# A gated cross-attention and feed-forward block, second 256 tokens: ScalarE's root moved one hi part on, pieces of the fourth weight sum released later

## The diff under test

`lo_done` counts VectorE's lo parts over both halves; 16 (`HB`) of them belong to each half, and `KH` is 8. In the second half the four pieces of S4 waited for lo parts 12, 13, 14, 15; they now wait for lo parts 12, 14, 15, 15. ScalarE's root over the next rows came after hi part 12 in both halves; in the second half it now comes after hi part 13. In the first half it stays.

```diff
             beside = [KH + NF + k for k in range(NF)] + [HB + 2 * k + 1 for k in range(NF)] + \
-                     [HB + KH + m for m in range(KH)]
+                     [HB + KH + m for m in range(KH // 2 + 1)] + [2 * HB - 2, 2 * HB - 1, 2 * HB - 1]
...
                     if halves and n == (10 if part is None else 11):
                         copy_probsT(next_c, halves)
-                    if halves and n == 12:
+                    if halves and n == (12 if part == 0 else 13):
                         root(norms, next_c, halves)
```

## The program it belongs to

```python
def reference(x, ctx, mask, g_xattn, g_ffn, ...):          # x: 2 x 1024 x 256
    x = x + tanh(g_xattn) * attention(layernorm(x), ctx, mask)
    h = layernorm(x); h = concat([h, -h], -1)
    h = relu(s0 * (h @ sign(k0))) * 2                        # to 1024
    h = relu(s1 * (h @ sign(k1))) * 2                        # to 1024
    h = s2 * (h @ sign(k2))                                  # to 256
    return x + tanh(g_ffn) * h
```

## Where the time went without the edit

| what | value |
|---|---|
| median of 3 runs | 196.12 us (196.03 to 196.58) |
| profiled execution, its own time | 196.1 us |
| its span | 194.3 us |
| TensorE (PE) busy | 188.9 us, 97% |
| VectorE (DVE) busy | 132.7 us, 68% |
| ScalarE (ACT) busy | 97.9 us, 50% |
| GpSimd (POOL) busy | 100.8 us, 52% |
| granted TensorE clock | 1.00 |
| chain that ended last | PE 93%, DVE 3%, ACT 1%, issue 1% |

### One profiled run, no edit

The page is one execution under the profiler, slowest core; times in us unless marked ns, Lnnn a source line. Parts: engine busy times, 40 slices in busy tenths (PEclk is TensorE's granted clock), DMA queues, the critical chain, the costliest instruction groups (busy, mean ns, idle before and its releaser), DMA issues.

```text
span 194.3 us, 4152 instructions
## 1 busy us (share of the span) xinstructions
PE 188.9 (97%) x1629; PEld 165.6 (85%) x1629; DVE 132.7 (68%) x328; ACT 97.9 (50%) x224; POOL 100.8 (52%) x113
## 2 busy tenths in 40 slices
PE   7999999999998999999999999999999999999994
PEld 3978888988986888998899889998898888888883
DVE  1677998768587679946985479937895177443531
ACT  4564641443605288750565289750646379604620
POOL 3577992366653447960264047950355048942640
PEclk9999999999999999999999999999999999999999
DMA  6999400000000020000000110000000110000002
GB/s 191 331 414 409 183 2 3 0 0 5 0 0 3 19 89 5 0 0 3 0 0 3 45 63 3 0 5 2 0 3 0 68 43 0 0 3 0 3 29 79
DMA packets 3907, 9.75 MB, mean 50 GB/s; under 512 B 432, under 2 KB 1328, under 8 KB 3888
## 3 DMA queue, kind: packets, MB, share of 16 engines
q1 hardware_dynamic: 3312, 8.44, 11.4%
q10 hardware_dynamic: 576, 1.05, 1.6%
HBM read 7.39 MB, written 2.10 MB: 49 GB/s over the span
## 4 chain that ended last, share of the span: by engine, by line
PE 93%; DVE 3%; ACT 1%; issue 1%; DVEq 0%
PE hid L1047 38%; PE hid L969 12%; PE aux L1100 11%; PE hid L1035 11%; PE aux L1014 4%; PE aux L892 3%; PE hid L934 3%; PE aux L915 3%; PE aux L1138 2%; PE aux L927 2%; PE hid L1108 1%; DVE x_sb L673 1%; PE aux L1108 1%; DVE xn L686 1%; PE aux L907 1%
## 5 line engine op out<-in xcount | busy, mean ns | idle before, releaser
L416 POOL TENSOR_TENSOR h_lo<-diff_T,h_hi 128x512 f16<-128x512 f32 x18 | 20.9, 1172 | 32.9 <-ACT diff_T L499 32.9
L410 POOL TENSOR_TENSOR T_lo<-diff_T,T_hi 128x512 f16<-128x512 f32 x24 | 27.0, 1158 | 9.6 <-ACT T_hi L485 9.6
L1047 PE MATMUL hid<-T_lo,S 128*128 128x256 f16 x144 | 21.6, 273 | 0.0
L1047 PE MATMUL hid<-T_hi,S 128*128 128x256 f16 x144 | 21.6, 273 | 0.0
L497 ACT ACTIVATE h_hi<-diff_T 128x512 f16<-128x512 f32 x18 | 11.3, 627 | 16.2 <-DVE diff_T L780 16.1
L1035 PE MATMUL hid<-nT_hi,W 128*128 128x256 f16 x96 | 18.3, 273 | 0.0
L1035 PE MATMUL hid<-nT_lo,W 128*128 128x256 f16 x96 | 18.3, 273 | 0.0
L969 PE MATMUL hid<-h_hi,W 128*128 128x256 f16 x128 | 16.6, 273 | 0.0
L969 PE MATMUL hid<-h_lo,W 128*128 128x256 f16 x128 | 16.6, 273 | 0.0
L404 POOL TENSOR_TENSOR h_lo<-r,h_hi 128x512 f16<-128x512 f32 x6 | 6.9, 1157 | 17.3 <-ACT h_hi L505 17.3
L1047 PEld LDWEIGHTS hid<-T_lo,S 128*128 128x128 f16 x144 | 14.1, 98 | 1.6
(11 more groups left out here) (169 smaller groups left out, 451.6 us busy)
## 6 DMA issues: line engine op xcount, KB each, us to landing
k_sb<-k SPq DMA_DIRECT2D x3, 512.0 KB, 9.0
xT_sb<-xT SPq DMA_DIRECT2D x3, 512.0 KB, 13.0
x_sb<-x SPq DMA_DIRECT2D x3, 512.0 KB, 12.2
out<-x_sb SPq DMA_DIRECT2D x3, 512.0 KB, 2.6
xT_sb<-xT SPq DMA_DIRECT2D x2, 256.0 KB, 7.6
out<-x_sb SPq DMA_DIRECT2D x4, 128.0 KB, 1.9
wfc_bfc_sb<-wfc_bfc ACTq DMA_DIRECT2D x1, 384.0 KB, 7.3
wkT_sb<-wkT ACTq DMA_DIRECT2D x1, 256.0 KB, 3.6
```

The lines of the kernel that those rows point to most:

```text
L410: nc.gpsimd.tensor_tensor(lo[:, pair(q)], diff[name][:, pair(q)], hi[:, pair(q)], ALU.subtract).then_inc(operand_lo[name], 1)
L416: nc.gpsimd.tensor_tensor(h2[1][at], total[name][:, pair(u)], h2[0][at], ALU.subtract).then_inc(out_lo[name], 1)
L1047: last = nc.tensor.matmul(product_ps(name, u)[:, m], weights[:, k, column:column + P], operand[features][i][:, k], start=(k == 0 and i == ...
```

## On the chip

New time over old: 0.9927, so faster.

The changed kernel takes 194.75 us (median of 6 runs, 194.68 to 195.08) against 196.14 us before (6 runs): 1.39 us less. The ratio is 0.9927 with a 95% interval of 0.9914 to 0.994. The profiled execution has a span of 192.9 us, against 194.3 us.

What follows compares the result with a forecast made beforehand. The prediction took TensorE (97% busy) to bound the kernel; its 0.95 us wait and 0.43 us of longer transposes, 1.38 us, were to go whole: 196.12 - 1.38 = 194.74, said as 194.8 us, range 194.4 to 195.6.

Steps and rivals of the forecast that it cites:

- What was to be had: End of the second half: TensorE's 0.95 us wait before the transposes plus 0.43 us in them, at most 1.38 us.
- The root: Second half: behind hi part 13 it lets lo part 13 run beside it; normalising starts at 58.95 us, not 59.59.
- The piece of the weight sum: Released by lo part 14, it leaves the first two normalised tiles alone: 0.64 us instead of 1.57, 0.9 us less.
- A margin that was not there: TensorE comes free near 60.25 us, wants the second pair 0.43 us later; all four tiles stand at 60.3: no wait.
- The feared way to slower: Three stacked S4 pieces stretch last lo parts and next f16 split, holding TensorE some 2 us, near 196.8 us; slower 0.04.

## Review

### Why the prediction was right

The forecast was 194.8 us; measured were 194.75 us. The main cause is that TensorE no longer stands for the normalised rows at the end of the second half: from the start of its last lo matmuls there to its first output-row matmul it took 3.13 us before and 1.76 us after, 1.37 us less, and the time fell by 1.39 us. Two things together brought it about.

**What was to be had.** The forecast put the loss at 0.95 us before the transposes plus 0.43 us between them, 1.38 us, and said it would go whole. It did, to 0.01 us: the transposing matmuls show no idle time before them any more, and they last 0.89 us in the chain instead of 1.30. From the first output row to the end the chain takes 129.5 us in both kernels, so nothing was paid back later.

**The root.** The forecast said that ScalarE, which works in order, had held hi part 13 (its f16 rounding of hidden tile 13) behind the root over the next rows (a logarithm and an exponential), which was waiting for VectorE's variances, and with it the lo part that VectorE runs ahead of the normalising. The kernel before shows that order:

```profile
58.41 0.30 ACT L425 ACTIVATE norms_log<-norms_mean_var,eps 128x4 f32<-128x4 f32 x1 [4.70 <-DVE norms_mean_var L612]
...
58.85 0.64 ACT L459 ACTIVATE h_hi<-hid 128x256 f16<-128x256 f32 x2
```

With the root behind it, hi part 13 runs at 56.78 us, as soon as TensorE has finished the tile, lo part 13 at 58.27 us, beside the root, and the normalising starts at 59.03 us instead of 59.59. The forecast had 58.95 us, the end of the root in the kernel before; it put nothing for the way from ScalarE to VectorE, and the root's end at 58.92 us and the first tile lie 0.11 us apart. With the root alone moved the kernel took 195.19 us, and TensorE's stretch shrank by 0.76 us, not by 1.37: the earlier lo part also released a GpSimd add of the fourth weight sum earlier, at 58.91 us, and the first tile could not end before that add did.

**The piece of the weight sum.** The forecast said that the GpSimd add beside the normalising stretched it, and that without the add two of the four normalised tiles would take 0.64 us. The effect was right, its size and its picture were a little off. Two tiles take 0.73 us and four 1.38 us, because the 0.64 us had been read from the two later tiles of a pipelined run, counted from the end of the tile before. And the add did not slow two tiles: in the kernel before the first took 0.41 us and the second alone 1.25 us, to 0.15 us after the add's end. The two by themselves, from narrower stretches:

```profile
59.59 0.41 DVE L686 TENSOR_SCALAR xn<-x_sb,norms_mean_var,norms_guess 128x256 f32<-128x256 f32 x1
```

```profile
59.91 1.25 DVE L686 TENSOR_SCALAR xn<-x_sb,norms_mean_var,norms_guess 128x256 f32<-128x256 f32 x1
```

In the changed kernel the whole run of four so ended at 60.41 us and not at 60.3. With the adds alone released later, and the root left in its old place, the kernel took 195.42 us and TensorE's stretch shrank by 0.82 us.

**A margin that was not there.** The forecast held that TensorE comes free near 60.25 us and wants the second pair of tiles 0.43 us later, near 60.68, while all four stand at 60.3: almost 0.4 us to spare. That was misread. It took the 0.95 us for which the transposing matmuls stood idle, but the weight loads ahead of them had waited 1.23 us in the kernel before, from 59.97 us on. In the changed kernel the first of these loads starts at 59.96 us and the fifth, the first of the second pair, would be due near 60.40; it starts at 60.46, 0.05 us after the last tile's end. The load behind it follows after 0.06 us instead of 0.11, and the transposes last 0.89 us in the chain against 0.87 in a later chunk of the kernel before, so the wait cost about 0.02 us. That the whole gain came, with the tiles 0.1 us later than forecast and no margin left, was in part luck.

**How the shares add up.** Alone the edits gain 0.76 and 0.82 us at this spot, together 1.37 and not 1.58. TensorE can't gain more than its whole wait, and with both edits the tiles stand as good as when it asks for them.

**The feared way to slower** was that the three pieces, now in a row from 61.49 us, would stretch the last lo parts and the f16 split of the normalised rows. They run beside the last of the two lo parts and both splits; the lo parts take 0.75 us together and the splits 1.40 us, both as in the kernel before. There two of the three adds already ran beside the same instructions, so the rows before could have shown that neither needed to be feared; with a piece released earlier, the lo parts run without any add beside them, and take 0.75 us too.

The direction of the move was not what mattered. A kernel with the root moved, but the second piece released earlier instead of later, so that it ran beside the attention rows and the statistics, took 194.83 us, with 1.77 us for TensorE's stretch, as against 1.76.

### What to carry to other kernels

When an engine that works in order has a step that waits for another engine, look for ready work queued behind it that a third engine needs; one place in the order was worth 0.76 us here. When one instruction of a run of equal ones on VectorE lasts two or three times the others, look at what GpSimd does at that moment, and move the GpSimd instruction, earlier or later, beside VectorE work that it does not hold. Judge two such edits together, since the wait that they remove is shared. To see when TensorE wants an operand, read the wait of its weight loads too, and not only that of its matmuls.

### What the runs showed of the hardware

In these runs a GpSimd add of two f16 tiles in SBUF held back an f32 `tensor_scalar` of VectorE from SBUF to SBUF. With the root alone moved, the tile that issued 0.28 us after the add's start ended 0.14 us after its end and took 1.02 us instead of 0.41. In the kernel before it was the other way round first: the add issued while a tile was running, and lasted 1.25 us instead of 1.16, and then it held the next tile to 0.15 us after its end.

The same stands in the later chunks of both kernels, where GpSimd subtracts an f16 tile from an f32 one. One place in the kernel before, from narrower stretches:

```profile
95.61 1.38 DVE L686 TENSOR_SCALAR xn<-x_sb,norms_mean_var,norms_guess 128x256 f32<-128x256 f32 x1
```

```profile
95.69 1.16 POOL L416 TENSOR_TENSOR h_lo<-diff_T,h_hi 128x512 f16<-128x512 f32 x1 [9.65 <-ACT diff_T L499]
```

This tile ended 0.14 us after the subtraction. Another, which issued at 140.99 us with 0.59 us of a subtraction still to go, took 0.74 us and ended 0.15 us after it. So a held tile ends at the same distance behind the GpSimd instruction whether it had lain beside it for 0.59 or for over 1.1 us: it was held, and did not go on at a lower rate. In the later chunks TensorE shows no wait for the normalised tiles, so there it costs nothing.

The Trainium skill, page "SBUF — State Buffer", section "Who interferes with whom", says that the ports that VectorE's two-port modes share with GpSimd are an exclusive lock, and that the instruction that comes first keeps them for its whole length. The trace agrees: a tile waits out the add, which itself keeps its 1.16 us, and the tiles behind it are back at 0.40 us. Two things are left open. A tile takes 0.40 us alone and yet ends 0.14 to 0.15 us after the add's recorded end, so it starts to move before that end or the end is recorded late. And the tile at 95.61 us starts by the record 0.08 us before the subtraction that holds it, so recorded starts do not tell by themselves which of the two comes first.

What was not held is as useful. The attention rows (`scalar_tensor_tensor` with one of its two tiles in PSUM) took 0.476 us each in the median where adds ran beside all four, and 0.474 us where an add ran beside the first ones alone. The statistics, which read one tile in SBUF, took 1.41 us for four whether an add ran beside the first of them or none did. The Trainium skill, page "SBUF — State Buffer", section "Who interferes with whom", also says that a VectorE instruction with at most one SBUF input, outside the two-port modes, does not contend with GpSimd; the attention rows agree with that.
